# Message linear maps of a four-layer graph network: three matrix products instead of four, and two in the third layer's second map

## What was changed

For each linear map the features are laid out anew, so that the cross-product part of the first group and the vectors change places and each group needs one product only: three products a tile, on 160, 96 and 96 columns of result instead of 64 or 128, 96, 128 and 96. In the second map of the third layer the vectors times y0 are no longer formed on VectorE (the multiply of L1956 is gone): y0 is applied to 96 columns of the result, as the scale of a second ScalarE copy. F2 and FT2 shrink to two groups of 128 columns, so that there are two transposes and two products (128 and 160 columns) a tile there. The cross product of the second map reads its vector's first component from another place in O2. The diff, cut:

```diff
-    message_weights(tile, "l2b", [(D["L2_gnn_Ws_vlin"], 0)], D["L2_gnn_Wv_vlin"])
+    wb, wc, wx = (D["L2_gnn_Wv_vlin"][a:b, :] for a, b in ((0, 64), (64, 96), (96, 128)))
+    tile("l2b_t0", [128, 128], ((slice(0, 96), slice(32, 96)), D["L2_gnn_Ws_vlin"]), ((slice(96, 128), slice(0, 32)), wx),
+         ((slice(96, 128), slice(96, 128)), wc))
+    tile("l2b_t1", [128, 160], ((slice(0, 32), slice(0, 32)), wc), ((slice(32, 64), slice(32, 64)), wc),
+         ((slice(0, 32), slice(64, 96)), wx), ((slice(32, 64), slice(96, 128)), wx), ((slice(64, 128), slice(128, 160)), wb))
...
-        ("w2_ss", 0, 64, 0), ("w2_vv0", 64, 32, 0), ("w2_vv1", 96, 32, 0),
-        ("w2_vv1", 0, 32, 1), ("w2_vv1", 32, 32, 1), ("w2_sv", 64, 64, 1),
-        ("w2_vs", 0, 32, 2), ("w2_vs", 32, 32, 2), ("w2_vs", 64, 32, 2))])
+        ("w2_ss", 0, 64, 0), ("w2_vv0", 64, 32, 0), ("w2_vs", 96, 32, 0),
+        ("w2_vs", 0, 32, 1), ("w2_vs", 32, 32, 1), ("w2_sv", 64, 64, 1),
+        ("w2_vv1", 0, 32, 2), ("w2_vv1", 32, 32, 2), ("w2_vv1", 96, 32, 2))])
...
+            scale("l2b_t0", slice(96, 128), slice(0, 32), float(np.sqrt(0.5)))
+            scale("l2b_t1", slice(0, 64), slice(64, 128), float(np.sqrt(0.5)))
+            scale("l2b_t0", A, slice(32, 128), W["l2_w2"][:, 0:1])
+            scale("l2b_t1", A, slice(0, 64), W["l2_w2"][:, 1:2])
+            scale("l2b_t1", A, slice(128, 160), W["l2_w2"][:, 1:2])
+            scale("l2b_t0", slice(96, 128), slice(0, 32), W["l2_w2"][96:128, 2:3])
+            scale("l2b_t1", slice(0, 64), slice(64, 128), W["l2_w2"][0:64, 2:3])
...
-    tile(tag + "_t0", [96, width], *[((slice(0, 96), slice(o, o + s.shape[1])), s) for s, o in scalar])
-    tile(tag + "_x0", [128, 96], ((slice(96, 128), slice(0, 32)), wx))
-    tile(tag + "_t1", [128, 128], ((slice(0, 32), slice(32, 64)), wx), ((slice(32, 64), slice(64, 96)), wx),
-         ((slice(64, 128), slice(96, 128)), wb))
-    tile(tag + "_t2", [96, 96], *[((slice(32 * d, 32 * d + 32), slice(32 * d, 32 * d + 32)), wc) for d in range(3)])
+    tile(tag + "_t0", [128, width + C1], *[((slice(0, 96), slice(o, o + s.shape[1])), s) for s, o in scalar],
+         ((slice(96, 128), slice(width, width + C1)), wc))
+    tile(tag + "_t1", [128, 96], ((slice(0, 32), slice(0, 32)), wc), ((slice(32, 64), slice(32, 64)), wc),
+         ((slice(64, 128), slice(64, 96)), wb))
+    tile(tag + "_t2", [96, 96], *[((slice(32 * d, 32 * d + 32), slice(32 * d, 32 * d + 32)), wx) for d in range(3)])
...
-F_A, F_D, F_X, F_B, F_C, F_W = 0, 64, 96, 192, 256, 384
+F_A, F_D, F_C, F_B, F_X, F_W = 0, 64, 96, 192, 256, 384
+F2_X, F2_W = 96, 256
...
-def dve_cross(nc, dve, i, O, tmp, Y, c0, x0, u0, S, tag):
+def dve_cross(nc, dve, i, O, tmp, Y, c0, X, u0, S, tag):
 
     first, second, done = S.sem(tag + "_first"), S.sem(tag + "_second"), S.sem(tag + "_done")
     wait(dve, done, i)
-    X = lambda a, b: O[:, :, x0 + C1 * a:x0 + C1 * b]
     T = lambda n, a, b: comp(tmp[:, n, :, C1 * a:C1 * b], b - a)
     tt = nc.vector.tensor_tensor
     tt(T(0, 0, 3), bcast(O[:, :, u0:u0 + C1], 2, 3), Y(0, 3), ALU.mult)
-    tt(T(1, 0, 2), comp(X(1, 3), 2), Y(2, 4), ALU.mult)
-    tt(T(1, 2, 3), comp(X(0, 1), 1), Y(4, 5), ALU.mult)
-    tt(T(2, 0, 1), comp(X(2, 3), 1), Y(1, 2), ALU.mult)
-    tt(T(2, 1, 3), comp(X(0, 2), 2), Y(2, 4), ALU.mult).then_inc(first, 1)
+    tt(T(1, 0, 2), X(1, 3), Y(2, 4), ALU.mult)
+    tt(T(1, 2, 3), X(0, 1), Y(4, 5), ALU.mult)
+    tt(T(2, 0, 1), X(2, 3), Y(1, 2), ALU.mult)
+    tt(T(2, 1, 3), X(0, 2), Y(2, 4), ALU.mult).then_inc(first, 1)
...
+def rotated(O):
+
+    return lambda a, b: comp(O[:, :, 256 + C1 * a:256 + C1 * b], b - a)
...
-def pe_turn(nc, pe, i, k, F, psF, ident, S, tag, ahead):
+def pe_turn(nc, pe, i, k, F, psF, ident, S, tag, ahead, groups=3):
 
     wait_apart(pe, S.sem(tag + "_FT"), i * TM + k + 1 - ahead, S.sem("pe_passed"))
-    for g in range(3):
+    for g in range(groups):
         last = nc.tensor.transpose(psF[:, P * g:P * g + P], F[:, k, P * g:P * g + P], ident[:, :])
     last.then_inc(S.sem(tag + "_turned"), 1)
...
 def pe_maps(nc, pe, i, k, FT, o, W, w, scalars, S, tag, ahead):
 
-    c0, x0 = scalars, scalars + C1V
+    first, second = scalars + C1, scalars + P
     f = FT[:, k, :]
     wait_apart(pe, S.sem(tag + "_FT"), i * TM + k + 1, S.sem("pe_passed"))
     wait_apart(pe, S.sem(tag + "_O"), i * TM + k + 1 - ahead, S.sem("pe_passed"))
-    nc.tensor.matmul(o[:, 0:scalars], f[0:96, 0:P], W[w + "_t0"][:, :], start=True, stop=True, skip_group_check=True)
-    nc.tensor.matmul(o[:, x0:x0 + C1V], f[:, 0:P], W[w + "_x0"][:, :], start=True, stop=False, skip_group_check=True)
-    nc.tensor.matmul(o[:, x0:x0 + P], f[:, P:2 * P], W[w + "_t1"][:, :], start=False, stop=True, skip_group_check=True)
-    nc.tensor.matmul(o[:, c0:c0 + C1V], f[0:96, 2 * P:3 * P], W[w + "_t2"][:, :], start=True, stop=True,
+    nc.tensor.matmul(o[:, 0:first], f[:, 0:P], W[w + "_t0"][:, :], start=True, stop=True, skip_group_check=True)
+    nc.tensor.matmul(o[:, first:second], f[:, P:2 * P], W[w + "_t1"][:, :], start=True, stop=True, skip_group_check=True)
+    nc.tensor.matmul(o[:, second:second + C1V], f[0:96, 2 * P:3 * P], W[w + "_t2"][:, :], start=True, stop=True,
                      skip_group_check=True).then_inc(S.sem(tag + "_linear"), 1)
 
 
-def act_move(nc, act, i, k, FT, psF, S, tag):
+def pe_maps_y0(nc, pe, i, k, FT, o, W, S, tag, ahead):
+
+    f = FT[:, k, :]
+    wait_apart(pe, S.sem(tag + "_FT"), i * TM + k + 1, S.sem("pe_passed"))
+    wait_apart(pe, S.sem(tag + "_O"), i * TM + k + 1 - ahead, S.sem("pe_passed"))
+    nc.tensor.matmul(o[:, 0:P], f[:, 0:P], W["l2b_t0"][:, :], start=True, stop=True, skip_group_check=True)
+    nc.tensor.matmul(o[:, P:288], f[:, P:2 * P], W["l2b_t1"][:, :], start=True, stop=True, skip_group_check=True)\
+        .then_inc(S.sem(tag + "_linear"), 1)
+
+
+def act_move(nc, act, i, k, FT, psF, S, tag, width=F_W):
 
     act.wait_ge(S.sem(tag + "_turned"), i * TM + k + 1)
     wait(act, S.sem(tag + "_linear"), (i - 1) * TM + k + 1)
-    nc.scalar.activation(FT[:, k, :], psF[:, 0:F_W], ACT.Copy).then_inc(S.sem(tag + "_FT"), 1)
+    nc.scalar.activation(FT[:, k, :], psF[:, 0:width], ACT.Copy).then_inc(S.sem(tag + "_FT"), 1)
 
 
 def act_result(nc, act, i, k, O, o, width, S, tag):
 
     act.wait_ge(S.sem(tag + "_linear"), i * TM + k + 1)
     nc.scalar.activation(O[:, k, :], o[:, 0:width], ACT.Copy).then_inc(S.sem(tag + "_O"), 1)
...
+def act_result_y0(nc, act, i, k, O, o, y0, S, tag):
+
+    act.wait_ge(S.sem(tag + "_linear"), i * TM + k + 1)
+    sides = lambda t: t.rearrange("p (d c) -> p d c", c=C1V)[:, 0:3:2, :]
+    nc.scalar.activation(sides(O[:, k, :]), sides(o[:, 0:288]), ACT.Copy)
+    nc.scalar.activation(O[:, k, C1V:2 * C1V], o[:, C1V:2 * C1V], ACT.Copy, scale=y0).then_inc(S.sem(tag + "_O"), 1)
...
+                    dve_cross(nc, dve, i, O[u], tmp, lambda a, b: dirs_of(dirs, i, a, b), 128, rotated(O[u]), 224, S, "cross")
...
+        FT, FT2 = S.sb("FT", [P, TM, F_W]), S.sb("FT2", [P, TM, F2_W])
...
-                    sp.dma_start(D["val"][:, bass.ds(i * TM, TM), :], O2[u][:, :, 0:CX]).then_inc(sem(f"stored{u}"), 16)
+                    sp.dma_start(D["val"][:, bass.ds(i * TM, TM), :], O2[u][:, :, C1:C1 + CX]).then_inc(sem(f"stored{u}"), 16)
...
-                        act_move(nc, act, m[0], k, FT2, psF[:, 1, :], S, "lin2")
+                        act_move(nc, act, m[0], k, FT2, psF[:, 1, :], S, "lin2", F2_W)
...
-                        act_result(nc, act, i, n, O2[u], psO[:, 1, :], O2_W, S, "lin2")
+                        act_result_y0(nc, act, i, n, O2[u], psO[:, 1, :], y0_of(i, n), S, "lin2")
...
-                        pe_turn(nc, pe, i, k, F2[u], psF[:, 1, :], W["ident"], S, "lin2", 1)
+                        pe_turn(nc, pe, i, k, F2[u], psF[:, 1, :], W["ident"], S, "lin2", 1, 2)
                     if m := two_behind(i_of, TURN2, k):
                         i, u, j, n = m
-                        pe_maps(nc, pe, i, n, FT2, psO[:, 1, :], W, "l2b", 64, S, "lin2", 1)
+                        pe_maps_y0(nc, pe, i, n, FT2, psO[:, 1, :], W, S, "lin2", 1)
...
-                    tt(comp(prod[:, :, :]), comp(F2[u][:, :, F_X:F_X + C1V]), Y(i)(0, 3), ALU.mult).then_inc(sem("prod2"), 1)
-                    y0 = y[:, bass.ds(i * TM, TM), 0:1].rearrange("p t c -> p (t c)")
-                    tt(F2[u][:, :, F_C:F_C + C1V], F2[u][:, :, F_X:F_X + C1V], bcast(y0, 2, C1V), ALU.mult)
+                    tt(comp(prod[:, :, :]), comp(F2[u][:, :, F2_X:F2_X + C1V]), Y(i)(0, 3), ALU.mult).then_inc(sem("prod2"), 1)
...
-                    dve_cross(nc, dve, i, O2[u], tmp, Y(i), 64, 160, 256, S, "cross2")
+                    thirds = comp(O2[u][:, :, 0:3 * C1V])
+                    X = lambda a, b: thirds[:, :, 0:2 * b - 1:2, 0:C1] if a == 0 else comp(O2[u][:, :, 160 + C1 * a:160 + C1 * b], b - a)
+                    dve_cross(nc, dve, i, O2[u], tmp, Y(i), 96, X, 256, S, "cross2")
```

(25 more changed lines are left out.)

## What the kernel has to compute

```python
def _cg_tp(s, v, y0, y1, w_ss, w_sv, w_vs, w_vv0, w_vv1):
    out_s = jnp.concatenate([w_ss * s * y0[:, None], w_vv0 * (jnp.einsum('eci,ei->ec', v, y1) / SQRT3)], axis=-1)
    out_v = jnp.concatenate([(w_sv * s)[:, :, None] * y1[:, None, :],
        (w_vs * jnp.ones_like(v[..., 0]))[..., None] * v * y0[:, None, None],
        (w_vv1 * jnp.ones_like(v[..., 0]))[..., None] * (jnp.cross(v, y1[:, None, :]) / SQRT2)], axis=1)
    return (out_s, out_v)
...
m1_s, m1_v = _cg_tp(msg_s, msg_v, y0, y1, w1[:, :CS], w1[:, CS:2 * CS], ...)
a = (m1_s @ W_alpha).reshape(e, H, AS_)
...
val_s = m1_s @ Ws_val
val_v = jnp.einsum('ecx,cd->edx', m1_v, Wv_val)
val_v = val_v * jax.nn.sigmoid(val_s @ Wg)[..., None]
val_s = jax.nn.sigmoid(val_s)
m2_s, m2_v = _cg_tp(val_s, val_v, y0, y1, w2_ss, w2_sv, w2_vs, w2_vv0, w2_vv1)
hs = (m2_s @ Ws_vlin).reshape(e, H, AS_)
hv = jnp.einsum('ecx,cd->edx', m2_v, Wv_vlin).reshape(e, H, AV, 3)
```

## Where the time went without the edit

| what | value |
|---|---|
| time, median of 3 | 12888.82 us |
| profiled execution, its own time | 12909.57 us |
| its span | 12907.8 us |
| TensorE busy | 9889.2 us (77%) |
| VectorE busy | 8807.1 us (68%) |
| GpSimd busy | 8161.8 us (63%) |
| ScalarE busy | 4714.1 us (37%) |
| first layer's edges, 1291 to 1614 us: TensorE, VectorE, ScalarE, GpSimd busy | 303.23, 251.86, 165.90, 261.59 us; TensorE clock 0.83 |
| third layer's edges, 8390 to 8713 us: the same | 323.00, 303.17, 233.44, 208.09 us; TensorE clock 0.94 |
| VectorE L953 waiting for the weights of L1900, 8500 to 9500 us | 42.4 us in 17 waits, longest 3.0 us |

### Profiler output for the unedited kernel

How to read it: one execution, slowest core, us unless ns; L and a number is a source line. 1 busy time by engine, 2 the same in 40 slices (tenths; PEclk the granted TensorE clock), 3 DMA queues, 4 the chain that set the end, 5 groups by cost and what they waited for, 6 DMA issues and landing times. The chain is left out here.

```text
span 12907.8 us, 240346 instructions
## 1 busy us (share of the span) xinstructions
PE 9889.2 (77%) x54203; PEld 7993.4 (62%) x54203; DVE 8807.1 (68%) x21902; ACT 4714.1 (37%) x11245; POOL 8161.8 (63%) x8692
## 2 busy tenths in 40 slices
PE   2999999954655666666655699999999465899985
PEld 2888888854544322222225599999999354555654
DVE  4677777787643555555554599999999665667763
ACT  1455555530022222222212377777777001333331
POOL 4788888845733888888870466666664483666650
PEclk7788888877865777777775699999999686899995
DMA  3455544425610788888883222222222463333331
GB/s 90 107 114 115 114 114 115 113 68 140 169 45 19 129 132 131 132 131 131 132 141 138 73 74 75 75 74 74 73 75 64 105 170 79 84 87 88 88 86 42
DMA packets 1339117, 1294.03 MB, mean 100 GB/s; under 512 B 504078, under 2 KB 1142018, under 8 KB 1338374
## 3 DMA queue, kind: packets, MB, share of 16 engines
q0 software_dynamic: 347904, 594.12, 24.9%
q1 hardware_dynamic: 913612, 653.03, 18.8%
q10 hardware_dynamic: 77498, 45.68, 1.2%
HBM read 781.38 MB, written 510.73 MB: 100 GB/s over the span
## 5 line engine op out<-in xcount | busy, mean ns | idle before, releaser
L625 POOL DMA_INDIRECT e_gs<-tab_src,e_ix x1568 | 1720.9, 1098 | 940.0 <-DMA e_ix<-in_dst 520.8
L625 POOL DMA_INDIRECT e_gd<-tab_dst,e_ix x1568 | 1613.3, 1029 | 477.8 <-issue 477.8
L676 PE MATMUL e_psS<-e_rows,e_same 128*128 128x480 f32 x1568 | 1123.0, 884 | 856.3 <-DVE e_same L650 856.3
L694 POOL DMA_INDIRECT acc<-e_sums,e_row x784 | 1249.6, 1594 | 238.8 <-issue 207.4
L676 PEld LDWEIGHTS e_psS<-e_rows,e_same 128*128 128x128 f32 x1568 | 434.2, 294 | 1551.2 <-issue 1524.2
L581 PE MATMUL e_psF<-w_ident,e_F 128*128 128x128 f32 x7056 | 1342.9, 304 | 18.6 <-ACT e_FT L602 12.7
L608 ACT ACTIVATE e_O<-e_psO 128x352 f32<-128x352 f32 (+1 forms) x2352 | 1048.1, 446 | 765.2 <-PE e_psO L594 737.3
L1603 POOL DMA_INDIRECT e_g<-tab_src,e_er x976 | 961.4, 985 | 519.7 <-issue 277.0
L1392 PE MATMUL s_psS<-s_wv,s_hot 128*128 128x168 f32 (+1 forms) x3904 | 790.7, 357 | 626.2 <-POOL s_wv L1350 243.3
L602 ACT ACTIVATE e_FT<-e_psF 128x384 f32<-128x384 f32 x2352 | 1146.6, 487 | 309.1 <-PE e_psF L581 273.8
L1392 PEld LDWEIGHTS s_psS<-s_wv,s_hot 128*128 128x128 f32 x3904 | 682.9, 225 | 733.3 <-issue 541.1
(11 more groups left out here) (481 smaller groups left out, 25751.5 us busy)
## 6 DMA issues: line engine op xcount, KB each, us to landing
s_val<-val SPq DMA_DIRECT2D x488, 320.0 KB
val<-e_O SPq DMA_DIRECT2D x392, 320.0 KB
acc<-w_zeros SPq DMA_DIRECT2D x392, 139.5 KB
n_ag<-acc SPq DMA_DIRECT2D x56, 960.0 KB
e_krow<-in_src_t SPq DMA_DIRECT2D x196, 256.0 KB
sums<-e_total SPq DMA_DIRECT2D x244, 192.0 KB
e_es<-in_es SPq DMA_DIRECT2D x196, 130.0 KB
e_gs<-tab_src,e_ix POOLq DMA_INDIRECT x1568
```

The lines of the kernel that those rows point to most:

```text
L625: pool.indirect_dma_start(into[t][u][:, k, :], None, tables[t], bass.IndirectOffsetOnAxis(ix[u][:, t, k:k + 1], 0))\
L676: nc.tensor.matmul(psS[(k) % len(psS)], T["same"][u][:, k, :], values[:, k, :], start=True, stop=True)\
L694: pool.indirect_dma_start(acc[k], bass.IndirectOffsetOnAxis(T["row"][u][:, k:k + 1], 0), T["sums"][u][:, k, :], None, compute_op=ALU.add). ...
```

## Measured

The kernel now needs 1.6% less time.

The changed kernel takes 12689.34 us (median of 8 runs, 12656.88 to 12710.57) against 12891.3 us (median of 8) for the kernel before: a ratio of 0.9837, 95% interval 0.9823 to 0.985. The profiled execution took 12709.56 us, its span 12707.5 us.

A forecast was written before the change was run, and what follows sets the result against it. TensorE and VectorE bound the third layer's edge stage; afterwards VectorE's 12.86 - 0.48 + 0.26 = 12.64 us a macro, 196 x 1.06 = 208 us saved if its wait goes. With most gone: 12,715 us, range 12,640 to 12,815.

The forecast's parts named there:

- Main cause: Third layer's edge stage: TensorE and VectorE at their limit together, TensorE busy throughout, VectorE 303.17 of 323 us.
- TensorE stops being the limit: Third layer's edge stage: TensorE saves 0.5 to 0.6 us a tile, over 2 us a macro, ending near 11 us.
- VectorE's own work sets the new pace: Third layer's edge stage: a macro falls from 13.70 to 12.64 us if VectorE's wait for L1900 goes.
- VectorE's wait for the weights: Third layer's edge stage, L1900: 0.58 us a macro; gain 208 us if it goes, 94 us if all stays.
- The likeliest case: Whole kernel: most of VectorE's wait for the weights of L1900 gone, giving 12,715 us.
- The 0.48 us for the multiply of 548 ns: Third layer's edge stage, L1956: VectorE saves about 0.48 us a macro once overlap with neighbours is taken off.
- The first layer gives nothing: First layer's edge stage: GpSimd sets the pace, so one product fewer a tile gains nothing.
- ScalarE gains about 1 us a macro: Third layer's edge stage: one more ScalarE instruction a tile, fewer columns; about 1 us on 9.9 us a macro, still fits.
- A falling clock turns the gain round: Third layer: TensorE's clock falls from 0.95 towards 0.84, L1900 stalls outgrow VectorE's saving; near 12,960 us; slower: 0.04.

## Afterwards

### Why the prediction was right, point by point

**Main cause.** In the third layer's edge stage TensorE set the pace: it was busy for 323 of 323 us, and VectorE followed less than 0.6 us a macro (four edge tiles) behind it. The change took about 2.6 us a macro, at full clock, off TensorE, which is far more than could be used: the pace passed to VectorE, and the macro went from 13.63 to 12.63 us. From the first to the last macro that is 194.5 us, nearly the whole gain of 202 us. Part of that is TensorE's relief and part is the multiply by y0 taken off VectorE, and the second is worth something only after the first. With the multiply left out of the kernel before, the time stayed (ratio 0.9997, 0.9983 to 1.0012). With three products alone and the multiply kept, 12925.39 us became 12804.63, 121 us less, and a macro took 13.01 us. With the multiply put back into the changed kernel it took 12798.66 us, 93.6 more than the changed kernel with an extra product in the first layer, whose result nothing reads, 12705.04, on the same chip.

**TensorE stops being the limit: right, with its saving undersized and its slack oversized.** The prediction gave 0.5 to 0.6 us a tile by columns, which put TensorE near 11 us a macro, idle for a seventh of the time. Measured on the timeline at full clock, three products take 0.69 us instead of 0.87 and two transposes 0.22 instead of 0.33, as forecast. The two products of the second map take 0.50 us instead of 0.87: 0.37 saved, where the sum had at least 0.22. That makes 0.66 us a tile. Yet TensorE was busy for 951.90 of the 1000 us from 8500 on, 12.0 us a macro, and so idle for a twentieth of the time only; the granted clock of that stretch was 0.87, against 0.95 before the change. The surplus bought nothing: three products alone left VectorE without a wait for TensorE already.

**VectorE's own work sets the new pace: right, the close figure partly luck.** The prediction said 12.64 us a macro if VectorE's wait for the weights that TensorE refills went; it came to 12.63, with VectorE busy 316.66 of 323 us. The agreement to 0.01 us is partly luck. The prediction began from 13.70 us a macro, which counts 73 whole macros in 1000 us; from the first to the last macro it is 13.63, and the same working from there gives 303.17 / 323 x 13.63 - 0.48 + 0.26 = 12.57 us. Of the wait, 42.4 us in 1000 before, 3.4 were left. The likeliest case of 12,715 us kept some 34 us of it, where 196 x 3.4 / 79 = 8 us were left; that term was 26 us too careful. The 0.48 us for the multiply of 548 ns is nearly confirmed: with it put back a macro took 13.06 us beside 12.62, 0.45 us or 87 us over the stage; the rest of the 93.6 us between those two kernels is of the size of the differences outside the stage that are told below.

The Trainium skill, "Trainium Kernel Development and Optimization", section Performance Expectations, calls matmul busy time a bad metric for how close a kernel is to roofline, because matmuls are pipelined. Here it is also a bad guide to the engine that sets the pace: TensorE shows 305.71 of 323 us busy after the change, yet VectorE waits for it 3.4 us in 1000.

**The first layer gives nothing: right.** GpSimd sets the pace there: its gathers, one more operation and the gaps in which it issues them fill the time, 81 macros in 1000 us before and after. The saved product, given back to TensorE as a fourth product that nothing reads, changed nothing (12705.04 us, ratio 0.9826 beside the change's 0.9837).

**ScalarE gains about 1 us a macro: right by the lengths of its instructions, wrong by its busy time, harmless.** In 8500 to 9500 us the lengths of its instructions add up to 827.5 us before and 965.5 after, 11.28 and 12.19 us a macro, so 0.91 us more. Its busy time, in which instructions that overlap are not counted twice, was 723.66 and 761.18 us, 9.86 and 9.61 us a macro. The gain is there, and a larger overlap of neighbours hides it. ScalarE's rows in 8500 to 9500 us of the changed kernel:

```profile
L620 ACT ACTIVATE e_FT<-e_psF 128x256 f32<-128x256 f32 x316 | 121.8, 386 | 103.0 <-PE e_psF L590 103.0
...
L634 ACT ACTIVATE e_O<-e_psO,e_y 128x96 f32<-128x96 f32 x316 | 109.5, 347 | 0.0
...
L633 ACT ACTIVATE e_O<-e_psO 128x192 f32<-128x192 f32 x316 | 106.3, 336 | 34.5 <-PE e_psO L612 29.4 <-issue 1.4
```

One copy of the second map took 411 ns and a move of the turned features 486 ns before; now they take 336 + 347 and 386, by mean lengths 172 ns more a tile. The Trainium skill, "ScalarE: Activation LUTs", section What ACT_TABLE_LOAD costs, gives an activation a fixed cost, larger by about 93 ns where an operand is a pointer to one value per partition. The rows agree in kind: 96 columns with the scale y0, one value per partition, take 347 ns, longer than 192 without at 336.

**A falling clock turns the gain round: did not happen, though the clock fell.** The rival said that a TensorE with idle time is granted a lower clock, that VectorE's waits for it grow past what VectorE saves, and that the kernel ends near 12,960 us. The granted clock in the stage went from 0.94 to 0.88, as feared, but the wait shrank from 42.4 to 3.4 us in 1000. The slack that the lighter TensorE has in each macro covers the slow stretches. It did so at lower clocks too: in the run with the extra product in the first layer the clock was 0.85, the wait 9.1 us in 1000 and a macro 12.62 us.

**What is open.** Outside the stage, parts with the same code differ by up to some 35 us between profiled executions (the time from the last macro of the stage to the end is 2917.3 us before, 2901.0 after, 2918.5 with the multiply put back, 2935.1 with it left out of the kernel before); nothing was run on that.

### What to carry to other kernels

Where two engines are close to their limit in one stage, work taken off the second alone buys nothing, and work taken off the first buys only the distance to the second (here 13.63 to 13.01 us a macro): size a change by the engine that will be last afterwards, with its small gaps, and not by the instructions removed. Read that engine's waits, not the busy share of TensorE, to see which of the two it is. The same edit in a stage that another engine paces (here the gathers on GpSimd) is worth zero.

### What was not expected of the hardware

TensorE's half-clock stretches became more frequent once it had idle time, and yet cost next to nothing. Of the 500 windows of 2 us from 8500 to 9500 us, 54 had a granted clock below 0.75 before the change and 131 after it. Five such windows of the changed kernel (TensorE, weight loads, VectorE, ScalarE, GpSimd, clock):

```profile
8810.00:8812.00 2.00, 0.76 (x5) 0.43 (x4) 2.00 (x5) 1.87 (x7) 1.54 (x2) 1.00 0.21 52
8812.00:8814.00 2.00, 2.00 (x17) 1.91 (x17) 1.97 (x6) 0.96 (x2) 1.63 (x2) 1.00 0.36 87
8814.00:8816.00 2.00, 2.00 (x11) 1.92 (x11) 1.93 (x6) 0.61 (x2) 1.46 (x2) 0.54 0.25 63
8816.00:8818.00 2.00, 2.00 (x13) 2.00 (x12) 2.00 (x7) 1.21 (x5) 1.66 (x2) 0.61 0.85 226
8818.00:8820.00 2.00, 2.00 (x20) 1.98 (x19) 2.00 (x5) 1.74 (x8) 0.14 (x1) 1.00 0.18 41
```

TensorE had stood idle for 1.24 us before 8811.94; from 8814 to 8818 the granted clock is 0.54 and 0.61, that is mostly the lower level of 1.2 GHz. Three products that start at 8816.17 take 1.34 us there instead of 0.69. VectorE stays busy through all of it. Idle time is not the whole account: in the kernel before, the clock was 0.50 from 8828 to 8834 us, though the trace shows TensorE busy there and for many macros ahead. Why it fell then is open.

In the first layer, too, less work on TensorE went with a lower clock. In three runs with three products a tile the clock from 1291 to 1614 us was 0.78, 0.81 and 0.77, and TensorE was busy for 300.16, 291.17 and 299.40 of 323 us; in three with four products it was 0.83, 0.83 and 0.84, and busy for 303.23, 301.87 and 302.64. So its busy share barely fell with the work, and is no measure of it where the clock differs. The Trainium skill, "TensorE: Matmul & The Clock Gate", Part 1, says that the default state is throttled and activity releases it; the counts of slow windows and the first layer's clocks agree in direction, and the stretch from 8828 to 8834 us does not show it.
